# Splitting expert 2 by batch element and computing the gating logits with operands swapped

### Which function is being tuned?

```python
# x: (16, 256, 128); EMB, HID, E, TOPK = 128, 512, 8, 2
x = x + jnp.tanh(g_xattn[0]) * attention(_layernorm(x), ctx_512, ...)
x = x + jnp.tanh(g_ffn[0]) * ffn(_layernorm(x), ...)

def ffn(x, rw1, rb1, rw2, rb2, w1, b1, w2, b2):
    logits = jax.nn.silu(jnp.einsum('bsd,dh->bsh', x, rw1) + rb1)      # gating layer, 128 -> 512
    logits = jnp.einsum('bsh,he->bse', logits, rw2) + rb2              # 512 -> 8
    k_logits, k_index = jax.lax.top_k(logits, TOPK)
    k_prob = jax.nn.softmax(k_logits, axis=-1)
    out = jnp.zeros_like(xf)
    for e in range(E):
        we = jnp.sum(jnp.where(k_index_f == e, k_prob_f, 0.0), axis=-1)
        h = jax.nn.silu(xf @ w1[e] + b1[e]) @ w2[e] + b2[e]
        out = out + we[:, None] * h
    return out.reshape(B, S, D)
```

### What does the change do?

`HALVED` goes from 2 to 3, so that expert 2 is done by batch element too: its first half stands directly behind `router_down(0)` in the order of TensorE and ScalarE, its second half where the whole expert stood. `router_down` no longer takes the hidden units as the stationary operand with 8 moving columns, but the 128x8 weights of the gating layer as the stationary one and 256 tokens as the moving ones, one matmul for each m into its own group of 32 partitions of `ps_t`. ScalarE copies the four partial results to SBUF (`copy_router`, one for each batch element), TensorE transposes them in four blocks (`turn_router`), and VectorE adds the four parts with one reduction. VectorE clears `ps_t` once beforehand. The tanh on ScalarE, and `best_two`, `probabilities`, `pick_expert` and `add_gates` on VectorE, stand one tile m later, the picks one behind the other.

```diff
@@ -78,7 +78,7 @@
     M, NE = HID // P, E + 1
 
 
-    HALVED = 2
+    HALVED = 3
 
 
 
@@ -105,7 +105,10 @@
         return b * HALVED * M + e * M + m if e < HALVED else B * HALVED * M + (e - HALVED) * M + m
 
     def parts_no(e, m, b):
-        return b * M + m if e == 1 else B * M + (e - HALVED) * M + m
+        return b * (HALVED - 1) * M + (e - 1) * M + m if e < HALVED else B * (HALVED - 1) * M + (e - HALVED) * M + m
+
+    def last_part(e):
+        return B - 1 if e < HALVED else 0
 
 
     UNITS = [("cross", qt, i, kc) for i in range(GROUP) for qt in range(2) for kc in range(QUARTERS)]
@@ -231,7 +234,9 @@
         y_raw = xn[:, :, :].rearrange("p (s t) c -> p s (t c)", s=2)
         y_rec, y_scaled_sb = sb("y_rec", [P, 4 * GROUP]), sb("y_scaled_sb", [P, 4 * GROUP, D])
         y_tok, y_t = sb("y_tok", [P, B, 2, C]), sb("y_t", [P, T])
-        w_raw = ctx_in[:, 0:w["ffn_w"].shape[2]]
+        RAW = w["ffn_w"].shape[2]
+        w_raw, router_parts = ctx_in[:, 0:RAW], ctx_in[:, RAW:RAW + B * T]
+        assert M * 32 == P and RAW + B * T <= TC
 
         first_row = y_t[:, 0:P]
         ps_s = psum("ps_s", [P, BANKS, 512])
@@ -293,6 +298,7 @@
         RING_H, RING_O = BANKS, BANKS + 1
         ps_h, ps_o = ps_a, ps_s
         ps_t = ps_y[:, :, :].rearrange("p s t -> p (s t)")
+        ps_logits = ps_m[:, :].rearrange("p (t m r) -> p t m r", t=SUB, r=32)[:, :, :, 0:E]
         out_banks = [ps_o[:, n, :] for n in range(BANKS)] + [ps_m[:, :]]
         last_banks = [ps_o[:, 0, :], ps_o[:, 1, :]]
         score_banks = [ps_s[:, n, :] for n in range(BANKS)] + [ps_a[:, 0, :]]
@@ -344,6 +350,8 @@
         x_hi_done, x_lo_done = sem("x_hi_done"), sem("x_lo_done")
         up_ready = sem("up_ready")
         silu_done, hid_hi_done, hid_lo_done = sem("silu_done"), sem("hid_hi_done"), sem("hid_lo_done")
+        parts_zeroed, parts_added = sem("parts_zeroed"), sem("parts_added")
+        router_ps, router_copied = sem("router_ps"), sem("router_copied")
         logits_ps, logits_done = sem("logits_ps"), sem("logits_done")
         best_done, at_done, diff_done = sem("best_done"), sem("at_done"), sem("diff_done")
         tanh_done, prob_done, pick_done = sem("tanh_done"), sem("prob_done"), sem("pick_done")
@@ -712,19 +720,25 @@
                     pe.wait_ge(x_lo_done, b + 1)
                 pe.matmul(bank, up_hi[:, e, cols], x_lo[:, rows], start=False, stop=True).then_inc(up_ready, 1)
 
-            def router_down(b, t):
-
-                if b == 0 and t == 0:
+            def router_down(b):
+
+                if b == 0:
                     pe.wait_ge(fb_in, DMA)
-                    pe.wait_ge(y_copied, NG)
-                if t == 0:
-                    pe.wait_ge(silu_done, hidden_no(0, M - 1, b) + 1)
-                t += 2 * b
+                    pe.wait_ge(parts_zeroed, 1)
+                pe.wait_ge(silu_done, hidden_no(0, M - 1, b) + 1)
+                rows = slice(b * T, (b + 1) * T)
                 for m in range(M):
-                    mm = pe.matmul(ps_t[:, t * E:(t + 1) * E], hid[0][:, m, t * P:(t + 1) * P],
-                                   rw2_sb[:, m, :], start=(m == 0), stop=(m == M - 1))
-                if t % 2 == 1:
-                    mm.then_inc(logits_ps, 1)
+                    mm = pe.matmul(ps_t[32 * m:32 * m + E, rows], rw2_sb[:, m, :], hid[0][:, m, rows], start=True, stop=True)
+                mm.then_inc(router_ps, 1)
+
+            def turn_router():
+
+                pe.wait_ge(router_copied, B)
+                pe.wait_ge(x_lo_done, B)
+                for t in range(SUB):
+                    rows = slice(t * P, (t + 1) * P)
+                    mm = pe.transpose(ps_m[:, rows], router_parts[:, rows], ident[:, :])
+                mm.then_inc(logits_ps, 1)
 
             def down(e, m, b=0):
 
@@ -734,6 +748,8 @@
                         pe.wait_ge(weighed_done, e - RING_O)
                     elif e == 1:
                         pe.wait_ge(exp_done, len(SCORES))
+                    if e == RING_O:
+                        pe.wait_ge(parts_added, 1)
                 rows = slice(b * T, (b + 1) * T) if e < HALVED else slice(0, TR)
                 bank, hs = out_banks[(e - 1) % RING_O][:, rows], e % 2
                 pe.matmul(bank, down_hi[:, e - 1, m, :], hid_hi[hs][:, m, rows], start=(m == 0), stop=False)
@@ -872,28 +888,32 @@
             project(B - 1)
             up(1, 2)
             up(1, 3)
-            router_down(0, 0)
-            router_down(0, 1)
+            router_down(0)
+            for m in range(M):
+                up(2, m)
             down(1, 0)
             down(1, 1)
             turn_rows(1)
             down(1, 2)
             down(1, 3)
-            for e in range(HALVED):
+            for m in range(M):
+                down(2, m)
+            for e in range(2):
                 for m in range(M):
                     up(e, m, 1)
-            for t in range(2):
-                router_down(1, t)
-            for e in range(HALVED, NE):
+            router_down(1)
+            for e in range(2, NE):
                 for m in range(M):
                     if e < E:
-                        up(e, m)
+                        up(e, m, last_part(e))
                     elif m < M - 1:
                         for n in (0, 1) if m == 0 else (m + 1,):
                             up(e, n)
                     if e == 3 and m == 2:
                         transpose_gates()
-                    down(e - 1, m, B - 1 if e == HALVED else 0)
+                    if e == 2 and m == 1:
+                        turn_router()
+                    down(e - 1, m, last_part(e - 1))
             for m in range(M):
                 down(E, m)
             turn_sum()
@@ -994,7 +1014,7 @@
                 n, rows = hidden_no(e, m, b), rows_of(e, b)
                 act.wait_ge(up_ready, n + 1)
                 if m == 0 and e == 2:
-                    act.wait_ge(logits_ps, B)
+                    act.wait_ge(router_ps, b + 1)
                 elif m == 0 and e > 2:
                     act.wait_ge(down_ready, e - 2)
                 act.activation(hid[e % 2][:, m, rows], ps_h[:, (n + 1) % RING_H, 0:rows.stop - rows.start],
@@ -1004,6 +1024,12 @@
                 rows = rows_of(e, b)
                 act.wait_ge(silu_done, hidden_no(e, m, b) + 1)
                 act.activation(hid_hi[e % 2][:, m, rows], hid[e % 2][:, m, rows], ACT.Copy).then_inc(hid_hi_done, 1)
+
+            def copy_router(b):
+                act.wait_ge(router_ps, b + 1)
+                act.wait_ge(w_split, E)
+                rows = slice(b * T, (b + 1) * T)
+                act.activation(router_parts[:, rows], ps_t[:, rows], ACT.Copy).then_inc(router_copied, 1)
 
             def copy_gates_t():
                 act.wait_ge(gates_ps, 1)
@@ -1061,17 +1087,24 @@
                 silu(1, m)
             for m in range(M):
                 hidden_hi(1, m)
+            for m in range(M):
+                silu(2, m)
             rows_hi(1)
-            for e in range(HALVED):
+            copy_router(0)
+            for m in range(M):
+                hidden_hi(2, m)
+            for e in range(2):
                 for m in range(M):
                     silu(e, m, 1)
                     if e == 1 and m > 0:
                         hidden_hi(1, m - 1, 1)
-            for e in range(HALVED, NE):
+            for e in range(2, NE):
                 for m in range(M):
-                    silu(e, m)
-                    hidden_hi(*((e, m - 1) if m > 0 else (e - 1, M - 1, B - 1 if e == HALVED else 0)))
+                    silu(e, m, last_part(e))
+                    hidden_hi(*((e, m - 1, last_part(e)) if m > 0 else (e - 1, M - 1, last_part(e - 1))))
                     if e == 2 and m == 0:
+                        copy_router(1)
+                    if e == 2 and m == 2:
                         act.wait_ge(diff_done, 1)
                         act.activation(half_tanh, diff, ACT.Tanh, scale=0.5).then_inc(tanh_done, 1)
                     if e == 3 and m == 2:
@@ -1196,8 +1229,11 @@
 
             def best_two():
 
-                dve.wait_ge(logits_ps, B)
-                nc.vector.tensor_tensor(logits[:, :, :], ps_t[:, 0:SUB * E].rearrange("p (t e) -> p t e", e=E),
+                dve.wait_ge(logits_ps, 1)
+                nc.vector.tensor_reduce(logits[:, :, :], ps_logits.rearrange("p t m e -> p t e m"), AX_X, ALU.add
+                                        ).then_inc(parts_added, 1)
+                dve.wait_ge(parts_added, 1)
+                nc.vector.tensor_tensor(logits[:, :, :], logits[:, :, :],
                                         rb2_row.rearrange("p (a e) -> p a e", a=1).broadcast_to([P, SUB, E]),
                                         ALU.add).then_inc(logits_done, 1)
                 dve.wait_ge(small_set, 1)
@@ -1309,6 +1345,8 @@
                 if done == GROUPS + 1 and at == 2:
                     scale_rows(0)
             scale_y(NG - 1)
```

(18 more changed lines are left out.)

### What does the profiler show before the change?

One profiled execution on the slowest core, in us unless ns is written; L12 is line 12 of the kernel. 1 busy time (PEld: TensorE's weight loads), 2 busy tenths in 40 slices (PEclk: granted clock), 3 DMA queues, 4 the chain that ended last, 5 costly groups with the idle time before them and its releaser, 6 DMA issues.

```text
span 280.0 us, 5400 instructions; the slowest of 8 cores (278.4 to 280.0 us)
## 1 busy us (share of the span) xinstructions
PE 270.2 (96%) x1993; PEld 184.8 (66%) x1993; DVE 210.8 (75%) x569; ACT 186.5 (67%) x370; POOL 119.6 (43%) x131
## 2 busy tenths in 40 slices
PE   8989989999999999999999999999999899999994
PEld 3477956656766756766666666675455599888882
DVE  6479999998888977988888899997010154746996
ACT  1357306655776756876677566686899758988880
POOL 7395759424912930770680456150240142001540
PEclk9999999999999999999999999999999979999999
DMA  5446929912007005104402500300320000054001
GB/s 124 114 113 137 166 72 188 143 30 85 4 0 212 5 0 160 57 2 102 118 0 52 165 2 1 87 0 0 88 77 0 2 0 0 4 130 172 1 2 37
DMA packets 8837, 18.56 MB, mean 66 GB/s; under 512 B 1791, under 2 KB 4576, under 8 KB 8810
## 3 DMA queue, kind: packets, MB, share of 16 engines
q1 hardware_dynamic: 8810, 18.21, 26.7%
HBM read 11.07 MB, written 2.18 MB: 47 GB/s over the span
## 4 chain that ended last, share of the span: by engine, by line
PE 83%; DVE 10%; ACT 3%; issue 2%; POOL 0%; DVEq 0%; ACTq 0%; POOLq 0%
PE ps_s L523 20%; PE ps_y L604 16%; PE ps_a L571 11%; DVE max_x L1093 6%; PE ps_m L571 4%; PE ps_a L709 3%; PE ps_a L710 3%; PE ps_a L713 3%; PE ps_m L776 3%; PE ps_s L742 2%; PE ps_s L740 2%; PE ps_s L739 2%; PE ps_s L661 2%; PE ps_a L577 2%; ACT probs L924 1%
## 5 line engine op out<-in xcount | busy, mean ns | idle before, releaser
L1093 DVE TENSOR_REDUCE max_x<-ps_a 128x1 f32<-128x400 f32 (+1 forms) x189 | 98.8, 567 | 8.9 <-PE ps_a L571 8.3
L924 ACT ACTIVATE probs<-ps_s 128x512 f32<-128x512 f32 x154 | 80.5, 613 | 21.4 <-PE ps_s L523 21.0
L523 PE MATMUL ps_s<-q,kx 128*128 128x512 f32 x223 | 93.2, 429 | 0.0
L571 PE MATMUL ps_a<-kx,q 128*128 128x400 f32 (+1 forms) x189 | 68.1, 374 | 1.9 <-issue 1.2
L523 PEld LDWEIGHTS ps_s<-q,kx 128*128 128x128 f32 x223 | 41.2, 188 | 26.1 <-ACT probs L924 11.1
L1399 POOL TENSOR_SCALAR q<-q_rows,head_mask 128x512 fp32r<-128x512 f32 (+1 forms) x32 | 47.0, 1486 | 6.0 <-DMA q_rows<-q_parts 6.0
L924 ACT ACTIVATE k_parts<-ps_s 128x512 f32<-128x512 f32 x69 | 36.5, 615 | 9.2 <-PE ps_s L523 8.8
L1093 DVE TENSOR_REDUCE max_x<-ps_m 128x1 f32<-128x400 f32 (+1 forms) x67 | 38.0, 567 | 6.0 <-PE ps_m L571 6.0
L571 PEld LDWEIGHTS ps_a<-kx,q 128*128 128x128 f32 x189 | 35.7, 190 | 9.0 <-DVE max_x L1093 3.2
L604 PE MATMUL ps_y<-probs,v 128*9 128x256 f32 (+1 forms) x576 | 37.0, 380 | 0.1
L1410 POOL TENSOR_SCALAR_AFFINE_SELECT probs<-probs 128x512 f32<-128x512 f32 x11 | 7.0, 638 | 68.2 <-ACT probs L924 68.2
(11 more groups left out here) (210 smaller groups left out, 430.8 us busy)
## 6 DMA issues: line engine op xcount, KB each, us to landing
ctx_in<-in_ffn_w SPq DMA_DIRECT2D x8, 512.0 KB, 4.4
kx<-k_rows SPq DMA_DIRECT2D x12, 232.1 KB, 3.4
kx<-k_parts SPq DMA_DIRECT2D x9, 232.1 KB, 4.8
k_rows<-up_lo SPq DMA_DIRECT2D x3, 512.0 KB, 9.7
q_rows<-q_parts SPq DMA_DIRECT2D x21, 64.0 KB, 2.6
q<-gate_rows SPq DMA_DIRECT2D x2, 512.0 KB, 7.0
probs<-gate_rows SPq DMA_DIRECT2D x2, 512.0 KB, 8.6
q<-shift_t SPq DMA_DIRECT2D x8, 64.0 KB
```

What stands on the lines that cost most here:

```text
L523: pe.matmul(out, chunk, rows, start=True, stop=True).then_inc(scores_ready, 1)
L571: mm = pe.matmul(out[:, 0:width], q_n[:, i, CROSS, qt * P:(qt + 1) * P], kx[:, g, k0:k0 + width], start=True, stop=True)
L924: act.activation(out, score_banks[score_bank(number)].rearrange("p (i n) -> p i n", n=width), ACT.Exp, scale=SCALE).then_inc(exp_done, 1)
L1093: nc.vector.tensor_reduce(out, src, AX_X, ALU.max).then_inc(unit_reduced, 1)
```

### How long did it take before?

| | us |
|---|---|
| median of 3 runs | 281.70 |
| lowest, highest run | 281.41, 304.89 |
| the profiled execution's own time | 281.72 |
| its span, slowest of 8 cores (all: 278.4 to 280.0) | 280.0 |
| TensorE matmul busy | 270.2 (96%) |
| VectorE busy | 210.8 (75%) |
| ScalarE busy | 186.5 (67%) |
| GpSimd busy | 119.6 (43%) |
| share of the chain that ended last | TensorE 83%, VectorE 10%, ScalarE 3%, issue 2% |

### What happened to the run time?

New time over old: 1.0174, so slower.

The changed kernel takes 286.1 us (median of 5 runs, 285.90 to 286.41), against 281.41 us for the kernel before on the same chip. The ratio is 1.0174, with a 95% interval from 1.0159 to 1.019: 1.7% slower, and outside the predicted range of 278.9 to 282.5 us. The profiled execution took 285.9 us, and its slowest core had a span of 284.2 us against 280.0 us.

What follows compares the result with a forecast made beforehand. TensorE was taken to bound the kernel from 224 us on; 1.9 us less work and up to 1.7 us of clock, less 2.8 us of waits, left -0.8 us: 280.9 us, range 278.9 to 282.5.

Steps and rivals of the forecast that it cites:

- the term for these waits: Expert 2's high parts stand behind the rows and router copy, low parts following on VectorE: 0.5 us of waiting.
- The prediction's way to the other side: ScalarE's copies and gate chain delay low parts; another 3.5 us low-clock stretch costs 1.7 us, waits 1 us: 283.6 us.
- 1.9 us less of TensorE work: Gating products of 3.7 us removed; products of 1.0 us, turning of 0.6 us and halves of 0.2 us added.
- 1.7 us of low clock that might go: A 3.5 us stretch at clock 0.52 behind the first gating product might go, returning up to 1.7 us.
- 2.8 us of waits: TensorE gives back 2.8 us: PSUM bank 0.8, low parts 0.5, turning about 1, gates about 0.5 us.
- from 224 us on TensorE bounds the kernel: TensorE is busy almost without a gap, so less work there can shorten the span if ScalarE and VectorE feed it.
- Four float32 matmuls in four column groups: New gating product for each element, 256 columns per matmul: about 0.5 us each time, 1.0 us together.
- The wait for a PSUM bank: Fourth up of expert 2's first half waits for a bank freed by a silu behind four high parts: about 0.8 us.
- that for the copy ahead of the turning: Router copy stands behind 4.5 us of element 1's silus and high parts on ScalarE; the turning waits about 1 us.
- that for the gates: Gate chain starts later in TensorE's order, with a reduction more: about 0.5 us of waiting.

### Why was the prediction wrong?

The forecast was 280.9 us, 0.8 us faster; the kernel takes 286.1 us, 4.7 us slower than the 281.4 us before.

**The main cause: VectorE and GpSimd collide.** Splitting expert 2 put four two-input subtractions of 128x256 on VectorE exactly into the 4.2 us in which GpSimd splits the weights of expert 8 into high and low parts (two casts and two subtractions). They took 4.35 us instead of 1.43 us, and TensorE needs their results for expert 2's first `down`. With GpSimd's split moved behind them by one wait, and nothing else changed, the kernel took 281.48 us, 4.6 us less. The step that failed is the term for these waits: I gave "0.5 us" for the high and low parts of the first half, and did not look at what GpSimd does there. At the pace of rows in which GpSimd is idle (0.75 us for two subtractions) the term was about right: with the split moved, TensorE was idle there for 0.34 us ahead of a high part and for 0.06 us ahead of a low part. The kernel before had shown the price: its subtractions of 128x512 take 0.69 us by themselves, and 2.13 us for two beside a GpSimd addition. VectorE's timeline and GpSimd's, kernel before:

```profile
263.54 0.68 DVE L1170 TENSOR_TENSOR kx<-k_parts,q 128x512 fp32r<-128x512 f32 x1
264.39 2.13 DVE L1170 TENSOR_TENSOR kx<-probs,q 128x512 fp32r<-128x512 f32 x2 [0.18 <-ACT q L1006]
```

```profile
263.69 1.67 POOL L1476 TENSOR_TENSOR k_parts<-k_parts,v 128x512 f32<-128x512 f32 x1 [1.29 <-DVE v L1179]
```

The Trainium skill, page "SBUF — State Buffer", section "Who interferes with whom", names the mechanism: a VectorE instruction with two SBUF inputs contends with a GpSimd instruction that reads SBUF, as its second input comes through a read interface that the two share. The trace agrees where it can: these subtractions read both inputs from SBUF, and the four end at about 230.0, 230.7, 232.2 and 233.6 us, each 0.3 us behind the end of one of GpSimd's four instructions, all of which read SBUF. That GpSimd's reads are what held them is argued from this; the run shows that its split is.

**The second part: the waits brought the lower clock.** In 229 to 234 us TensorE was idle in pieces of up to 0.79 us, and from about 232 to 239 us the granted clock of the slowest core was 0.50, its 1.2 GHz level; the 24 ups of element 1 took 5.14 us instead of 3.19 us at full clock. With the same waits filled by 11 matmuls of no use the clock stayed at 1.00, the subtractions still took 4.36 us, and the kernel took 284.08 us. So of the 4.6 us between the changed kernel and the one with the split moved, 2.0 us are the clock and 2.6 us the collision. The prediction's way to the other side had named such a stretch, with 283.6 us; it had 1.7 us for the clock, near the 2.0 us, and 1 us of further waits, where the collision cost 2.6 us and the hoped-for gain was missing as well.

**The sum's own gain was not there.** The forecast of 0.8 us was 1.9 us less of TensorE work plus 1.7 us of low clock that might go, less 2.8 us of waits. The 1.9 us are right as work: each gating product went from 1.71 us to 0.54 us, and the turning took 0.41 us. With the gating change alone the kernel took 281.40 us, ratio to before 0.9994 [0.9983, 1.0004]. But the first product stands ahead of a transpose that waits for VectorE's normalised rows in both kernels: that transpose starts 2.88 us behind the start of the product before and 2.81 us after. The step that failed is "from 224 us on TensorE bounds the kernel": it was busy almost up to 227 us, yet the chain of waits of the kernel before ran there through the residual, the statistics and the rows, and not through the gating product (start us, us, what):

```profile
223.80 0.49 DVE x_new L1136
224.32 0.50 DVE stats L1145 x2
...
225.70 0.83 POOL rstd L1436
226.55 0.61 DVE k_parts L1156 x2
227.20 0.44 PE ps_m L690 x2
```

What the second product saved went to the turning and to the waits for its copy and for the gates.

**The clock's 1.7 us were worth far less.** The sum took the whole 1.7 us as a gain. In the kernel before only some cores had the low stretch: 34 of 136, counted over 17 runs by a mean clock of 0.994 or below, with a mean span of 279.7 us against 278.7 us for the others. So it cost a core about 1.0 us. The time goes by the slowest core, though, and single cores without it had up to 279.6 us, so losing it is worth about 0.5 us there (an estimate: 280.0 us less 279.5 us, the slowest core with and the slowest without it in the profiled execution).

It did go, and it hid a small loss. With the gating change alone or with the split moved, every core ran at a mean clock of 0.996 to 1.0, and yet the times were 281.40 us and 281.48 us. From the first gating product to expert 4, cores of the kernel before without the low stretch took 19.13 us; it was 19.40 us with the gating change alone and 19.57 us with both parts and the split moved. So at equal clock the change is 0.3 to 0.4 us slower even without its collision.

**What held.** Four float32 matmuls in four column groups take 0.54 us (0.5 forecast, from a row of the attention). The wait for a PSUM bank was 0.34 us (0.8 forecast), that for the copy ahead of the turning 0.43 us (1 forecast) and that for the gates 0.21 us (0.5 forecast): these three waits were there and smaller than forecast, and the one for the low parts, which I had put among the small ones, was larger than all of them.

The two parts of the change don't add: with the halves alone the kernel took 283.31 us, 1.6 us more than the kernel before by the ratio of 1.0058, and with the gating change alone nothing more. Part of this is the collision: behind the old, longer gating product TensorE turns element 1's rows later, GpSimd's split starts 0.16 us behind the start of the first subtraction instead of 0.11 us ahead of it, and the four take 3.34 us and not 4.35 us. The rest is the clock: in the profiled executions, with the halves alone, five of eight cores kept a clock of 1.00 in the stretch and three had about 3.4 us at 0.50, where in the changed kernel five cores had 3.4 us and three had 6.8 us. Why the clock falls on some cores and not on others, and for longer in one kernel, was not tested and stays open.

### What carries over to other kernels?

Before work with two SBUF inputs is moved on VectorE, look at what GpSimd does in the microseconds where it lands, and price it from a row that has the same company, not from the fastest row. Waits of TensorE are to be priced with the stretch behind them, where the clock may fall: here that took their cost from 2.6 to 4.6 us. When two kernels differ in how often the clock falls, compare a stretch on cores with the same clock: here the equal times of 281.4 and 281.5 us hid a loss of 0.3 us. Work taken from an engine counts only if the chain of waits runs through it: in this kernel TensorE was busy up to a wait for another engine, and being done sooner gained nothing.

### What did the runs show of the hardware?

VectorE and GpSimd went one for one: the four subtractions of 128x256 ended 0.78, 0.74, 1.42 and 1.42 us apart (the first counted from its start), the first two beside GpSimd's casts and the last two beside its subtractions of 128x512, against 0.36 us each undisturbed. GpSimd lost little: its second cast took 0.81 us instead of 0.62 us and its last subtraction 1.45 us instead of 1.30 us. On all eight cores the four took 4.34 to 4.36 us. The profile shows the held instructions as busy and not as waiting.

Idle pieces of TensorE of at most 0.79 us each, together some 1.9 us between 229 and 234 us on the slowest core, came with some 7 us at a granted clock of 0.50, which began among them. With 11 bfloat16 matmuls in them the clock stayed at 1.00.

The low stretch of the kernel before was on 34 of 136 cores (17 runs, mean clock of 0.994 or below). With the gating change alone it was on none of 80 (10 runs, 0.997 to 1.0). Which part of that change removed it was not tested.
